# Linear attention: two biases moved into matmuls, gelu reading PSUM, and a new order of the work on all engines

## The chip, the cores and the metric

One core of one Trainium2 chip. The metric is device time in microseconds (us) of one execution, the median of the runs shown.

## The reference, cut to what matters

A chain of four layers on `x` of 8 samples, 1024 positions, width 256. The change lies in the first half of it, which the kernel computes in one stage:

```python
Q = elu(x @ Wq + bq) + 1;  K = elu(x @ Wk + bk) + 1;  v = x @ Wv + bv
KV = sum_s(K * v);  Ksum = sum_s(K);  Z = 1 / (Q * Ksum + 1e-6)
x1 = layernorm(x + gelu((Q * KV * Z) @ Wo + bo))
x2 = layernorm(x1 + real(ifft(fft(x1) @ w)) + bias)   # fft, w, ifft are one real 256x256 matrix, wm
kqv = x2 @ W_kqv                                      # for the causal attention that follows
```

After it come the causal attention, an attention over samples, a routed mixture of experts and a last layernorm, which are not touched.

## The kernel before

The stage is `linear_attention_and_spectral`. It treats one sample per **turn** (eight turns, `turn(i, ...)`), and a turn has ten **slots** (`SLOTS`). In slot s each engine runs its own list of steps, in the order that the table `ORDER` gives for it, and every step does nothing in slots where it has no work. Engines meet only through semaphores; each engine takes its instructions strictly in the order written. `front(i + 1, s)` of the next sample runs inside the slots of sample i, by the table `FRONT`.

The steps of a turn, p being one of four pairs of 128-position tiles:

- *project_out* (TensorE, L340, slot p): the attention output times Wo, into `o_bank` (one PSUM bank). *add_bias* (VectorE, L535): `pre = o_bank + bo`, which frees the bank. *gelu* (ScalarE, L445): `g = gelu(pre)`.
- *residual_1* (VectorE, L565, slot p+1): `h = g + xs`, then the statistics (`residual_stats`, L523). *rstd_1* (GpSimd, L629): `inverse_std`, two small operations. *norm_x1* (VectorE, L544, slot p+2): `x1`. *x1_and_bias* (GpSimd, L622): `x1b = x1 + bias`.
- *turn_x1* (TensorE, L351, slot p+2): transposes x1 into `t_bank`, the one bank that all transposes share; *copy_x1* (ScalarE, L437) copies it to `x1t`. *times_m* (TensorE, L355, slot p+3): x1 times wm, into `m_bank`, one bank.
- *residual_2* (VectorE, L573, slot p+3): `h2 = m_bank + x1b`, which frees `m_bank`, then statistics. *rstd_2* (GpSimd, L633). *norm_x2* (VectorE, L553, slot p+4): `x2s`. *turn_x2* (TensorE) and *copy_x2* (ScalarE), slot p+4.
- *project_next* (TensorE, L371, slots 6 to 9 by the table `NEXT`): twelve units of 512 columns (eight of keys and queries, four of values) into two banks in turn. For keys and queries ScalarE writes the high bf16 part (*next_parts*, L453), VectorE the rest and the middle part (*next_rests*, L580), GpSimd the low part (*next_lows*, L637), and SyncE sends the three parts out. `parts` and `rest` have two buffers (`n % 2`), so ScalarE waits at L470 for the transfer of two units before.
- *front*: k, v and q units of the next sample (L311 on TensorE, L411 on ScalarE, L491 on VectorE one slot later). A q unit on VectorE is L496, L512, L515, L518 (reciprocal) and L520; the four of them (q4 to q7) are in slots 6 to 9.

Fp32 matmuls of 128x512 or 2 of 128x256 are one unit each below. Exp (L422) and gelu (L451) need different ScalarE tables, so an `ACT_TABLE_LOAD` stands between them.

Of the kernel before, what the change touches and what calls it, by code (L numbers as in the profile page):

```python
# [14 lines left out]
P = 128  # L15
# [90 lines left out]
def linear_attention_and_spectral(nc, xT, x, wq, bq, wk, bk, wv, bv, wo, bo2, bias2, w_kqv, ident, spectral, x2,  # L106
# [38 lines left out]
    with ExitStack() as ctx:  # L145
# [31 lines left out]
        pre = sb("pre", [P, 2, 2, D])  # L177
# [3 lines left out]
        x1b = sb("x1b", [P, NT, D])  # L181
        h2 = sb("h2", [P, NT, D])
# [7 lines left out]
        parts = sb("parts", [P, 2, 3, 512], BF16)  # L190
        rest = sb("rest", [P, 2, 512])
# [15 lines left out]
        o_added = sig("o_added", NPAIR, 1)  # L207
# [6 lines left out]
        x1b_done = sig("x1b_done", NPAIR)  # L214
# [3 lines left out]
        h2_done = sig("h2_done", NPAIR, 1)  # L218
# [34 lines left out]
        def _(sp):  # L253
# [10 lines left out]
            for k in range(2):  # L264
                sp.sem_inc(split_out[k].sem, split_out[k].start)
# [7 lines left out]
            def turn(i, more_x, more_xt):  # L273
# [6 lines left out]
                for n, (kind, half, c) in enumerate(SPLIT_ORDER):  # L280
                    if n == 4:
# [12 lines left out]
                        "o r p s -> p (o r) s"), parts[:, n % 2]).then_inc(split_out[n % 2].sem, 16)  # L294
# [8 lines left out]
            for k in range(2):  # L303
                sp.wait_ge(split_out[k].sem, split_out[k].at(N - 1, 3))

        @block.tensor
        def _(pe):
            pe.wait_ge(consts.sem, 12 * 16)
            pe.sem_inc(m_ready.sem, m_ready.start)
# [29 lines left out]
            def turn(i, next_front):  # L339
                def project_out(s):  # L340
                    if s < NPAIR:
                        p = s
                        pe.wait_ge(vp_done.sem, vp_done.at(i, (2 * p // 4) * 2 + 1))
                        pe.wait_ge(o_added.sem, o_added.at(i, p - 1))
                        for t in (2 * p, 2 * p + 1):
                            for k in range(DC):
                                mm = pe.matmul(o_bank[:, (t % 2) * D:(t % 2) * D + D], vp[:, k, t * P:t * P + P],
                                               w["o"][:, k, :], start=(k == 0), stop=(k == DC - 1))
# [53 lines left out]
        def _(act):  # L402
# [33 lines left out]
            def turn(i, next_front):  # L436
# [2032 lines left out]
```

## Time and profile before

| | us |
|---|---|
| median of 3 runs | 3351.65 (3351.07 to 3353.39) |
| the profiled execution | 3349.64 |
| its span, first to last instruction | 3347.8 |
| the stage of the change, in the span | 23.4 to 699 |
| TensorE busy, VectorE busy (whole span) | 2826.6, 2471.8 |
| mean granted TensorE clock | 0.903 |

A row of a timeline gives the start, the busy time, the engine, the line and what was written from what, and in brackets how long the engine was idle before it and who released it. A matmul row shows the duration to its last result; the next unit starts earlier, as units are pipelined. "PEclk" is the TensorE clock granted, 1.00 being 2.4 GHz and 0.50 being 1.2 GHz.

### The profile page before, as it was taken

What the parts mean: (1) busy time and instruction counts of PE and PEld (TensorE: products, weight loads), DVE (VectorE), ACT (ScalarE), POOL (GpSimd) and SP (SyncE); (2) the same over time, 40 slices, a digit from 0 to 9 for tenths busy, and PEclk for the clock granted to TensorE, in tenths of its full rate; (3) what the DMA queues carried; (4) which work ended last, traced back from release to release, by engine and by line L of the source; (5) the groups of instructions that cost most, each with busy time, mean ns of one, the idle gap of its engine ahead of it and who ended that gap; (6) DMA issues with size and microseconds to landing.
All of it is one profiled execution on the core that took longest, in us unless ns stands there. A gap on an engine that the chain in (4) does not pass through costs nothing. (4 is left out here: it accounts for less than half of the span.)

```text
span 3347.8 us, 47605 instructions
## 1 busy us (share of the span) xinstructions
PE 2826.6 (84%) x16804; PEld 1845.9 (55%) x16836; DVE 2471.8 (74%) x5355; ACT 1355.8 (40%) x2077; POOL 1443.6 (43%) x1584
## 2 busy tenths in 40 slices
PE   5888888769999999999956787534999999999992
PEld 2544544424444444444423555422889999999982
DVE  4888888768888888888717988757675666666663
ACT  2444444326666666666634444200221212222123
POOL 0223333312433432443338888613455555555434
PEclk8999999869999999999977777655999999999996
DMA  2222223274544454544211222221343343333226
GB/s 86 101 101 101 101 101 113 85 152 86 97 87 89 86 101 78 99 99 69 53 61 62 75 79 88 65 66 55 57 70 58 58 72 70 60 61 69 47 33 213
DMA packets 205407, 276.62 MB, mean 83 GB/s; under 512 B 39441, under 2 KB 162834, under 8 KB 201746
## 3 DMA queue, kind: packets, MB, share of 16 engines
q1 hardware_dynamic: 174450, 230.96, 26.7%
q0 software_dynamic: 30720, 42.62, 8.5%
q8 instruction: 134, 2.20, 0.3%
q14 instruction: 103, 0.84, 0.1%
HBM read 164.11 MB, written 109.40 MB: 82 GB/s over the span
## 5 line engine op out<-in xcount | busy, mean ns | idle before, releaser
L990 ACT ACTIVATE b_pt<-b_s 128x1024 f32<-128x1024 f32 (+3 forms) x768 | 603.7, 811 | 345.7 <-PE b_s L938 270.9
L1016 DVE TENSOR_REDUCE b_cmax<-b_ring 128x1 f32<-128x512 f32 (+2 forms) x704 | 464.6, 686 | 73.4 <-PE b_ring L895 54.1
L2200 ACT ACTIVATE e_hid<-e_h 128x512 f32<-128x512 f32 x320 | 192.0, 600 | 755.4 <-PE e_h L2158 722.4
L895 PE MATMUL b_ring<-b_aug_k,b_aug_q 108*128 108x512 bf16 (+3 forms) x1536 | 453.4, 336 | 44.1 <-DMA b_aug_k<-d_split 24.6
L2117 POOL DMA_INDIRECT d_rows_all<-e_out,e_row x160 | 264.8, 1655 | 287.1 <-DVE e_out L2262 250.5
L938 PE MATMUL b_s<-b_aug_q,b_aug_k 111*128 111x512 bf16 (+3 forms) x1280 | 382.1, 317 | 1.1 <-ACT b_pt L990 0.9
L2172 PE MATMUL e_o<-e_w_high,e_hid_high 128*128 128x256 f32 x1280 | 362.0, 283 | 0.0
L2172 PE MATMUL e_o<-e_w_low,e_hid_high 128*128 128x256 f32 x1280 | 361.6, 283 | 0.0
L2172 PE MATMUL e_o<-e_w_high,e_hid_low 128*128 128x256 f32 x1280 | 358.9, 280 | 0.0
L1124 POOL TENSOR_SCALAR_AFFINE_SELECT b_pt<-b_pt 128x512 f32<-128x512 f32 x256 | 162.6, 635 | 436.0 <-ACT b_pt L990 436.0
L1013 DVE CUSTOM_DVE_ANT_0 b_ring<-b_ring,b_mask_f 128x384 f32<-128x384 f32 (+1 forms) x512 | 314.7, 636 | 31.3 <-PE b_ring L895 25.4
L957 PE MATMUL b_av<-b_pt,b_v 128*32 128x512 f32 (+3 forms) x3072 | 327.3, 498 | 2.6 <-POOL b_pt L1124 2.6
L2262 DVE TENSOR_SCALAR e_out<-e_o,e_weight 128x256 f32<-128x256 f32 x160 | 70.0, 479 | 291.2 <-PE e_o L2172 291.1
L2158 PE MATMUL e_h<-e_xt_high,e_w_high 128*128 128x512 f32 x640 | 257.6, 402 | 0.0
L2158 PE MATMUL e_h<-e_xt_low,e_w_high 128*128 128x512 f32 x640 | 254.2, 397 | 0.0
L2158 PE MATMUL e_h<-e_xt_high,e_w_low 128*128 128x512 f32 x640 | 254.0, 397 | 0.0
L2172 PEld LDWEIGHTS e_o<-e_w_high,e_hid_low 128*128 128x128 f32 x1280 | 243.5, 190 | 0.0
L2230 DVE TENSOR_TENSOR e_hid_low<-e_hid,e_hid_high 128x512 fp32r<-128x512 f32 x320 | 223.0, 697 | 24.9 <-issue 1.3
L2172 PEld LDWEIGHTS e_o<-e_w_low,e_hid_high 128*128 128x128 f32 x1280 | 240.2, 188 | 1.7
L2172 PEld LDWEIGHTS e_o<-e_w_high,e_hid_high 128*128 128x128 f32 x1280 | 239.4, 187 | 1.8
L936 PE MATMUL b_s<-b_aug_q,b_aug_k 128*128 128x128 bf16 x1024 | 223.2, 222 | 1.0 <-ACT b_pt L990 0.8
L2105 POOL DMA_INDIRECT e_rows<-d_xw,e_token x160 | 182.9, 1143 | 70.2 <-issue 37.8
(241 smaller groups left out, 5637.4 us busy)
## 6 DMA issues: line engine op xcount, KB each, us to landing
d_split<-a_parts SPq DMA_DIRECT2D x64, 384.0 KB, 2.6
b_aug_q<-d_split SPq DMA_DIRECT2D x192, 128.0 KB, 4.3
b_aug_k<-d_split SPq DMA_DIRECT2D x192, 128.0 KB, 6.9
d_v<-a_vs SPq DMA_DIRECT2D x8, 2048.0 KB, 6.3
b_v<-d_v SPq DMA_DIRECT2D x16, 1024.0 KB, 10.6
e_w_full<-in_w SPq DMA_DIRECT2D x16, 1024.0 KB, 5.5
a_xt<-in_xT SPq DMA_DIRECT2D x8, 1024.0 KB, 7.1
a_xs<-in_x SPq DMA_DIRECT2D x8, 1024.0 KB, 5.4
```

What stands on the lines that cost most here:

```text
L895: mm = pe.matmul(own, q[0:SCORE_ROWS, hd, t * P:t * P + P], k[0:SCORE_ROWS, hd, 512 * kc:512 * kc + n_keys], start=n_keys > P, stop=not di ...
L936: mm = pe.matmul(s_bank[pair][:, hh, 0:P], keys, queries[:, 0:P], start=True, stop=True)
L938: mm = pe.matmul(s_bank[pair][:, hh, past:n], keys[0:ROWS], queries[0:ROWS, past:n], start=True, stop=True)
L957: mm = pe.matmul(av_bank[hh * VW:hh * VW + VW, lo - 512 * c:512], v[h % 2][:, j, g * G + hh, :], pt[:, k % 3, hh, 0:n], start=(j == 0), st ...
L990: act.activation(pt[:, k % 3, 2 * pair:2 * pair + 2, 0:n], s_bank[pair][:, :, 0:n], ACT.Exp).then_inc(exp_done.sem, 1)
L1013: dve.tensor_tensor_reduce(scores, scores, mask_f[:, 512 - n_keys:512], 1.0, -3e38, ALU.add, ALU.max, cmax[:, g, h0, t, kc:kc + 1]).then_i ...
L1016: dve.tensor_reduce(cmax[:, g, h0:h0 + heads, t, kc], by_head, AX.X, ALU.max).then_inc(ring_read.sem, 1)
L2117: pool.indirect_dma_start(rows_all, bass.IndirectOffsetOnAxis(ap=row[:, u % RING, a:a + 1], axis=0), out[:, u % 2, a, :], None, bounds_che ...
L2158: mm = pe.matmul(h_bank[n % H_BANKS][:, :], w[:, k, f * P:f * P + P], x[:, u % 2, k, :], start=(m == 0), stop=(m == len(terms) - 1))
L2172: mm = pe.matmul(o_bank[pair][:, (a % 2) * D:(a % 2) * D + D], h[:, u % 2, f, a * P:a * P + P], w[:, f, :], start=(m == 0), stop=(m == len ...
L2200: act.activation(hid[:, n % HID, :], h_bank[n % H_BANKS][:, :], ACT.Gelu).then_inc(gelu_done.sem, 1)
L2230: return dve.tensor_tensor(low, full, high, ALU.subtract)
```

## The change

- **Bias bo** is no longer added by VectorE: *add_bias* and `pre` are gone. At the start the bias is split into three bf16 rows (`bias_rows`), and each *project_out* begins with one bf16 matmul of 128x512, a matrix of ones times `bias_rows["o"]`, that starts the accumulation.
- **Bias and x1 of the second residual** go the same way: wm gets the identity added once, and each *times_m* begins with a matmul of `bias_rows["m"]`. `h2`, `x1b` and their steps are gone. Statistics and *norm_x2* read `m_bank` itself, so the bank is held until *norm_x2* is done.
- **gelu** reads `o_bank` and frees it; it stands first in ScalarE's slot.
- **h = g + xs** moves to GpSimd (*residual_1*), and so does the bf16 middle part (a copy ahead of the low part).
- `parts` and `rest` have four buffers, with four `split_out` semaphores.
- **ORDER** is new on four engines. Ahead of everything VectorE prepares the bias rows, and TensorE waits for it (`consts_set`).

```diff
     ORDER = {
-        "tensor": ("project_out", "front", "times_m", "turn_x1", "turn_x2", "project_next"),
-        "scalar": ("front", "copy_x1", "gelu", "copy_x2", "next_parts"),
...
+        "tensor": ("project_out", "front", "turn_x1", "turn_x2", "project_next", "times_m"),
+        "scalar": ("gelu", "front", "copy_x1", "copy_x2", "next_parts"),
...
@@ tensor
             pe.wait_ge(consts.sem, 12 * 16)
+            pe.wait_ge(consts_set.sem, consts_set.at(0))
...
-                        pe.wait_ge(o_added.sem, o_added.at(i, p - 1))
+                        pe.wait_ge(gelu_done.sem, gelu_done.at(i, p - 1))
+                        pe.matmul(o_bank[:, :], ones_b[:, :], bias_rows["o"][:, :], start=True, stop=False)
...
-                        pe.wait_ge(h2_done.sem, h2_done.at(i, p - 1))
+                        if i or p:
+                            pe.wait_ge(x2_done.sem, x2_done.at(i, p - 1))
+                        pe.matmul(m_bank[:, :], ones_b[:, :], bias_rows["m"][:, :], start=True, stop=False)
@@ scalar
-                        act.wait_ge(o_added.sem, o_added.at(i, p))
+                        act.wait_ge(o_ready.sem, o_ready.at(i, p))
 
                         act.wait_ge(h_done.sem, h_done.at(i, p - 2))
-                        act.activation(g[:, p % 2], pre[:, p % 2], ACT.Gelu_apprx_tanh).then_inc(gelu_done.sem, 1)
+                        act.activation(g[:, p % 2].rearrange("p t d -> p (t d)"), o_bank[:, :],
+                                       ACT.Gelu_apprx_tanh).then_inc(gelu_done.sem, 1)
...
-                            act.wait_ge(split_out[n % 2].sem, split_out[n % 2].at(i, n // 2 - 1))
-                            act.activation(parts[:, n % 2, 0, :], next_bank[at % 2][:, :], ACT.Copy,
+                            act.wait_ge(split_out[n % 4].sem, split_out[n % 4].at(i, n // 4 - 1))
+                            act.activation(parts[:, n % 4, 0, :], next_bank[at % 2][:, :], ACT.Copy,
@@ vector
+            for k in range(DC):
+                dve.tensor_tensor(w["m"][:, k, k * P:k * P + P], w["m"][:, k, k * P:k * P + P], eye[:], ALU.add)
...
+            for k, full in (("o", bo_b), ("m", bias_b)):
+                full = full[:].rearrange("p t d -> p (t d)")
+                for part in range(3):
+                    dve.drain()
+                    dve.tensor_copy(bias_part[:, part], full)
+                    dve.drain()
+                    dve.tensor_copy(bias_rows[k][32 * part:32 * part + 1, :],
+                                    bias_part[32 * part:32 * part + 1, part])
+                    if part < 2:
+                        dve.tensor_tensor(bias_rest[:, part], full, bias_part[:, part], ALU.subtract)
+                        full = bias_rest[:, part]
+            dve.drain()
+            dve.sem_inc(consts_set.sem, 1)
...
                         for t in (2 * p, 2 * p + 1):
-                            ins = dve.tensor_scalar(x2s[:, t, :], h2[:, t, :], mv[:, 1, t, 0:1], rstd[:, 1, t:t + 1],
-                                                    ALU.subtract, ALU.mult)
+                            ins = dve.tensor_scalar(x2s[:, t, :], m_bank[:, (t % 2) * D:(t % 2) * D + D],
+                                                    mv[:, 1, t, 0:1], rstd[:, 1, t:t + 1], ALU.subtract, ALU.mult)
...
+                def stats_2(s):
                     if 0 <= s - 3 < NPAIR:
                         p = s - 3
                         dve.wait_ge(m_ready.sem, m_ready.at(i, p))
-                        dve.wait_ge(x1b_done.sem, x1b_done.at(i, p))
-                        residual_stats(1, p, h2, m_bank[:, :].rearrange("p (t d) -> p t d", t=2), x1b, h2_done)
+                        moments(1, p, lambda t: m_bank[:, (t % 2) * D:(t % 2) * D + D])
@@ gpsimd
+                def residual_1(s):
+                    if 0 <= s - 1 < NPAIR:
+                        p = s - 1
...
+                        pool.wait_ge(gelu_done.sem, gelu_done.at(i, p))
                         hp = slice(2 * p, 2 * p + 2)
-                        pool.tensor_tensor(x1b[:, hp, :], x1[:, hp, :], bias_b[:], ALU.add).then_inc(x1b_done.sem, 1)
+                        pool.tensor_tensor(h[:, hp, :], g[:, p % 2], xs[:, hp, :], ALU.add).then_inc(h_done.sem, 1)
...
-                        pool.wait_ge(middle_done.sem, middle_done.at(i, n))
-                        pool.tensor_tensor(parts[:, n % 2, 2, :], rest[:, n % 2, :], parts[:, n % 2, 1, :],
+                        pool.wait_ge(rest_done.sem, rest_done.at(i, n))
+                        pool.tensor_copy(parts[:, n % 4, 1, :], rest[:, n % 4, :])
+                        pool.drain()
+                        pool.tensor_tensor(parts[:, n % 4, 2, :], rest[:, n % 4, :], parts[:, n % 4, 1, :],
                                            ALU.subtract).then_inc(split_done.sem, 1)
```

How the instructions stand, at the three places on which the prediction rests. First **TensorE in slot 5 of a turn**, before: the q4 unit (`a_act`), *times_m* of pair 2 (`a_mb`), then the transposes of x1 pair 3 and x2 pair 1 (`a_t`).

```order
L324 MATMUL a_act<-a_xt,a_wq 128x512 [waits a_er_ready]
L324 MATMUL a_act<-a_xt,a_wq 128x512
L362 MATMUL a_mb<-a_wm,a_x1t 128x256 [waits a_h2_done,a_turned_read]
L362 MATMUL a_mb<-a_wm,a_x1t 128x256 x3
L336 MATMUL a_t<-a_eye,a_x 128x128 [waits a_turned_read,a_x1_done]
L336 MATMUL a_t<-a_eye,a_x 128x128 x3
L336 MATMUL a_t<-a_eye,a_x2s 128x128 [waits a_turned_read,a_x2_done]
L336 MATMUL a_t<-a_eye,a_x2s 128x128 x3
```

And now (line numbers of the changed kernel):

```order
L323 MATMUL a_act<-a_xt,a_wq 128x512 [waits a_er_ready]
L323 MATMUL a_act<-a_xt,a_wq 128x512
L335 MATMUL a_t<-a_eye,a_x 128x128 [waits a_turned_read,a_x1_done]
L335 MATMUL a_t<-a_eye,a_x 128x128 x3
L335 MATMUL a_t<-a_eye,a_x2s 128x128 [waits a_turned_read,a_x2_done]
L335 MATMUL a_t<-a_eye,a_x2s 128x128 x3
L361 MATMUL a_mb<-a_bias_rows_m,a_ones_b 128x512 [waits a_x2_done,a_turned_read]
L364 MATMUL a_mb<-a_wm,a_x1t 128x256 x4
```

*times_m* moved behind both transposes, and it waits for x2 of the pair before instead of for h2.

**VectorE from the end of the q4 unit (slot 6) to norm_x2 of pair 3 (slot 7)**, before:

```order
L520 SCALAR_TENSOR_TENSOR a_vp<-a_q_t,a_kv,a_z_t 128x512
L525 TENSOR_TENSOR a_h<-a_mb,a_x1b 128x512 [waits a_x1b_done,a_m_ready]
L528 BN_STATS a_st<-a_h 128x6 x2
L531 BN_AGGR a_mv<-a_st 128x2 x2
L588 SCALAR_TENSOR_TENSOR a_rest<-a_next,a_parts 128x512 [waits a_split_done,a_high_done]
L592 CAST a_parts<-a_rest 128x512
L588 SCALAR_TENSOR_TENSOR a_rest<-a_next,a_parts 128x512 [waits a_split_done,a_high_done]
L592 CAST a_parts<-a_rest 128x512
L561 TENSOR_SCALAR a_x2s<-a_h,a_mv,a_rstd 128x256 [waits a_rstd_done1]
```

And now (line numbers of the changed kernel):

```order
L545 SCALAR_TENSOR_TENSOR a_vp<-a_q_t,a_kv,a_z_t 128x512
L598 SCALAR_TENSOR_TENSOR a_rest<-a_next,a_parts 128x512 [waits a_split_done,a_high_done] x2
L550 BN_STATS a_st<-a_mb 128x6 [waits a_m_ready]
L550 BN_STATS a_st<-a_mb 128x6
L553 BN_AGGR a_mv<-a_st 128x2 x2
L574 TENSOR_SCALAR a_x2s<-a_mb,a_mv,a_rstd 128x256 [waits a_rstd_done1]
```

The statistics moved behind the rests, directly ahead of the norm that needs their result; the add and the two casts are gone.

**GpSimd, the same place** (slot 5's *rstd_2* to slot 7), before, and then now:

```order
L615 TENSOR_SCALAR a_var<-a_mv 128x2 [waits a_mv_done1]
L618 TENSOR_TENSOR a_rstd<-a_var,a_neg_half 128x2 [waits a_eps_added1]
L615 TENSOR_SCALAR a_var<-a_mv 128x2 [waits a_mv_done1]
L618 TENSOR_TENSOR a_rstd<-a_var,a_neg_half 128x2 [waits a_eps_added1]
L643 TENSOR_TENSOR a_parts<-a_rest,a_parts 128x512 [waits a_middle_done] x8
```

```order
L624 TENSOR_SCALAR a_var<-a_mv 128x2 [waits a_mv_done1]
L627 TENSOR_TENSOR a_rstd<-a_var,a_neg_half 128x2 [waits a_eps_added1]
L654 CAST a_parts<-a_rest 128x512 [waits a_rest_done]
L656 TENSOR_TENSOR a_parts<-a_rest,a_parts 128x512
L654 CAST a_parts<-a_rest 128x512 [waits a_rest_done]
L656 TENSOR_TENSOR a_parts<-a_rest,a_parts 128x512
L624 TENSOR_SCALAR a_var<-a_mv 128x2 [waits a_mv_done1]
L627 TENSOR_TENSOR a_rstd<-a_var,a_neg_half 128x2 [waits a_eps_added1]
```

The last *rstd_2* of the turn, for pair 3, now stands behind two casts and two subtractions.

## Rows read from the trace of the kernel before

**Rows 1.** Windows: stretch, busy us (x instructions) of PE, PEld, DVE, ACT, POOL; PEclk, DMA, GB/s.

```profile
394.36:473.26 78.90, 64.86 (x209) 38.40 (x208) 64.72 (x119) 37.13 (x58) 23.68 (x28) 0.94 0.31 108
...
420.00:434.30 14.30, 10.55 (x47) 7.24 (x46) 12.24 (x33) 8.95 (x14) 6.77 (x9) 1.00 0.25 74
...
473.26:550.51 77.25, 62.99 (x210) 37.13 (x209) 63.19 (x117) 37.14 (x58) 23.71 (x28) 0.96 0.29 104
```

**Rows 2.** Groups on VectorE in the turn 394.36 to 473.26.

```profile
L592 DVE CAST a_parts<-a_rest 128x512 bf16<-128x512 f32 x8 | 4.4, 553 | 0.7
...
L525 DVE TENSOR_TENSOR a_h<-a_g,a_xs 128x512 f32<-128x512 f32 x4 | 2.7, 685 | 0.0
...
L541 DVE TENSOR_TENSOR a_pre<-a_o,a_bo_b 128x512 f32<-128x512 f32 x4 | 2.7, 664 | 0.0
```

**Rows 3.** Timeline of TensorE in the same turn.

```profile
394.36 1.89 PE L347 MATMUL a_o<-a_wo,a_vp 128*128 128x256 f32 x8
396.09 1.88 PE L324 MATMUL a_act<-a_xt,a_wk 128*128 128x512 f32 x4
...
446.26 1.12 PE L336 MATMUL a_t<-a_eye,a_x2s 128*128 128x128 f32 x4 [5.76 <-DVE a_x2s L561]
...
452.90 3.69 PE L383 MATMUL a_next<-a_w_next,a_x2t 128*128 128x256 f32 x16 [0.19 <-DVE a_rest L588]
...
468.05 5.38 PE L383 MATMUL a_next<-a_w_next,a_x2t 128*128 128x256 f32 x16 [2.10 <-DVE a_rest L588]
473.26 1.89 PE L347 MATMUL a_o<-a_wo,a_vp 128*128 128x256 f32 x8
```

**Rows 4.** Timeline of VectorE in the same turn.

```profile
410.41 0.75 DVE L528 BATCH_NORM_STATS2 a_st<-a_h 128x6 f32<-128x256 f32 x2
411.24 0.25 DVE L531 BATCH_NORM_AGGREGATE a_mv<-a_st 128x2 f32<-128x6 f32 x2
...
420.82 1.75 DVE L561 TENSOR_SCALAR a_x2s<-a_h,a_mv,a_rstd 128x256 f32<-128x256 f32 x2
...
433.67 0.74 DVE L561 TENSOR_SCALAR a_x2s<-a_h,a_mv,a_rstd 128x256 f32<-128x256 f32 x2 [1.14 <-POOL a_rstd L618]
434.32 0.42 DVE L496 TENSOR_SCALAR a_e_t<-a_e_t 128x512 f32<-128x512 f32 x1
...
440.27 0.68 DVE L525 TENSOR_TENSOR a_h<-a_mb,a_x1b 128x512 f32<-128x512 f32 x1
...
446.13 0.41 DVE L496 TENSOR_SCALAR a_e_t<-a_e_t 128x512 f32<-128x512 f32 x1
...
455.20 1.48 DVE L512 SCALAR_TENSOR_TENSOR a_q_t<-a_e_t,a_r_t 128x512 f32<-128x512 f32 x1
```

**Rows 5.** Timeline of GpSimd in the same turn.

```profile
420.83 1.27 POOL L627 TENSOR_TENSOR a_x1b<-a_x,a_bias_b 128x512 f32<-128x512 f32 x1
...
453.35 1.16 POOL L643 TENSOR_TENSOR a_parts<-a_rest,a_parts 128x512 bf16<-128x512 f32 x1 [7.29 <-DVE a_parts L592]
```

**Rows 6.** Timeline of ScalarE in the same turn.

```profile
404.48 1.28 ACT L422 ACT_TABLE_LOAD   x1
405.78 0.63 ACT L422 ACTIVATE a_e_t<-a_n_t 128x512 f32<-128x512 f32 x1
```

**Rows 7.** Groups on GpSimd and TensorE, whole span.

```profile
L895 PE MATMUL b_ring<-b_aug_k,b_aug_q 108*128 108x512 bf16 (+3 forms) x1536 | 453.4, 336 | 44.1 <-DMA b_aug_k<-d_split 24.6
...
L1124 POOL TENSOR_SCALAR_AFFINE_SELECT b_pt<-b_pt 128x512 f32<-128x512 f32 x256 | 162.6, 635 | 436.0 <-ACT b_pt L990 436.0
```

**Rows 8.** Timeline, the start of the stage and the last turn.

```profile
34.61 0.20 ACT L408 ACTIVATE a_minus_bk<-a_bk 128x2 f32<-128x2 f32 x1 [9.70 <-DMA a_eye<-in_ident]
...
37.24 3.78 PE L324 MATMUL a_act<-a_xt,a_wk 128*128 128x512 f32 x4 [16.84 <-DMA a_xt<-in_xT]
...
651.90 3.22 PE L362 MATMUL a_mb<-a_wm,a_x1t 128*128 128x256 f32 x8 [1.77 <-DVE a_h L525]
...
657.22 1.89 PE L362 MATMUL a_mb<-a_wm,a_x1t 128*128 128x256 f32 x8
```

More of the change, by code:

```diff
@@ L133, in linear_attention_and_spectral @@
     ORDER = {
-        "tensor": ("project_out", "front", "times_m", "turn_x1", "turn_x2", "project_next"),
-        "scalar": ("front", "copy_x1", "gelu", "copy_x2", "next_parts"),
-        "vector": ("front_k", "norm_x1", "norm_x2", "front_q", "residual_1", "residual_2", "next_rests", "add_bias"),
-        "pool": ("x1_and_bias", "rstd_1", "rstd_2", "next_lows"),
+        "tensor": ("project_out", "front", "turn_x1", "turn_x2", "project_next", "times_m"),
+        "scalar": ("gelu", "front", "copy_x1", "copy_x2", "next_parts"),
+        "vector": ("norm_x2", "norm_x1", "front_k", "stats_1", "front_q", "next_rests", "stats_2"),
+        "pool": ("residual_1", "rstd_1", "next_lows", "rstd_2"),
     }
@@ L189, in linear_attention_and_spectral @@
         x2t = sb("x2t", [P, DC, S])
-        parts = sb("parts", [P, 2, 3, 512], BF16)
-        rest = sb("rest", [P, 2, 512])
+        parts = sb("parts", [P, 4, 3, 512], BF16)
+        rest = sb("rest", [P, 4, 512])
         vs = sb("vs", [P, 2, NT, HH, VW])
@@ L263, in _ @@
             sp.sem_inc(v_out.sem, v_out.start)
-            for k in range(2):
+            for k in range(4):
                 sp.sem_inc(split_out[k].sem, split_out[k].start)
@@ L302, in _ @@
             sp.wait_ge(v_out.sem, v_out.at(N - 1))
-            for k in range(2):
-                sp.wait_ge(split_out[k].sem, split_out[k].at(N - 1, 3))
+            for k in range(4):
+                sp.wait_ge(split_out[k].sem, split_out[k].at(N - 1, 1))
         @block.tensor
@@ L363, in times_m @@
                                                x1t[:, p % 2, k, (t % 2) * P:(t % 2) * P + P], w["m"][:, k, :],
-                                               start=(k == 0), stop=(k == DC - 1))
+                                               start=False, stop=(t % 2 == 1 and k == DC - 1))
                         mm.then_inc(m_ready.sem, 1)
@@ L521, in front, with moments @@
                                                  z_t[:, n % 2, :], ALU.mult, ALU.mult).then_inc(vp_done.sem, 1)
-            def residual_stats(which, p, dst, a, c, done):
-                hp = slice(2 * p, 2 * p + 2)
-                dve.tensor_tensor(dst[:, hp, :], a, c[:, hp, :], ALU.add).then_inc(done.sem, 1)
-                dve.drain()
+            def moments(which, p, src):
                 for t in (2 * p, 2 * p + 1):
-                    dve.bn_stats(st[:, t, which, :], dst[:, t, :])
+                    dve.bn_stats(st[:, t, which, :], src(t))
                 dve.drain()
@@ L606, in _ @@
             pool.sem_inc(split_done.sem, split_done.start)
+            pool.sem_inc(h_done.sem, h_done.start)
             pool.memset(neg_half[:, :], -0.5)
```

61 lines of the change are left out of this document (24 added, 37 removed).

## The prediction

> **What bounds the kernel now.** I read the windows first [rows 1]. A usual turn takes 78.9 us; VectorE is busy for 64.7 of them and TensorE for 64.9, so neither is full. In five of the seven turns that carry a next sample the period is 78.9 to 79.3, in two 77.3. I cut a turn at three marks: TensorE's first *project_out* (394.36), VectorE's start on q4 (434.32) and TensorE's unit v0 of project_next (452.90), up to the next first *project_out* (473.26) [rows 3, 4]. The three parts are 39.96, 18.58 and 20.36 us. In the first, the chain runs through all engines, pair by pair. In the second, VectorE works without a gap (q4, residual, rests, norm, q5) and TensorE waits 5.76 us for x2 of pair 3. In the third, TensorE's v2 and v3 units wait 2.10 us for a rest, which waits for ScalarE, which waits for the transfer that must free `parts`; after the gap the clock is at half, which is why the 2 units take 5.38 us instead of 3.69 [rows 3].
>
> **What is removed.** VectorE loses four residual adds with 2.7 us, four others of the same size, four *add_bias* with 2.7, and eight casts with 4.4: 12.5 us of 64.7 per turn [rows 2]. If VectorE set the pace alone, that would be 100 us over eight turns. I don't count it so: in-order steps on a chain give back only what the chain waits for. So I walk one turn by the new order, with the old durations, time 0 being the first *project_out*, the clock full.
>
> **Part one, to q4.** A unit of TensorE takes 1.73 from start to start [rows 3]; *project_out* and *times_m* get one bf16 matmul of 512 columns more. The stage has no bf16 matmul; in a later one those of about 108x512 take 0.336 on average, at mixed sizes and clocks [rows 7]. I take 0.2, between 0 and 0.34: eight are 1.6 per turn, on TensorE, which has 14 idle, and the chain gets one per step. Gelu frees bank o at 2.9, before the second *project_out* wants it at 5.4. ScalarE: gelu first means a table load ahead of each gelu and one ahead of each of the exps k0 to k3, eight a turn against six, at 1.28 [rows 6]. gelu 0 ends at 2.9, exp k0 at 7.1, gelu 1 at 9.1, exp k1 at 12.3, gelu 2 at 14.2, exp k2 at 17.9: it gates VectorE's k units. After each GpSimd *rstd_1* GpSimd goes straight on to *residual_1* of the next pair, whose gelu is done by then, in the same moment in which VectorE starts *norm_x1*. What such a meeting costs stands in the trace: the norm pair that started 0.01 us from GpSimd's add took 1.75 instead of 0.74 [rows 4, 5]. So norm_x1 of pairs 0 and 1 cost 1.0 more each, and k1 and k2 end at 15.1 and 21.1. Times_m of pair 0 is ready at 21.9, its statistics at 23.3, pair 1's result at 30.6.
>
> From there each slot is one closed cycle, because `m_bank` is now held until norm_x2 is done and *times_m* stands behind both transposes: statistics 1.1 (0.75 and 0.25 with gaps), rstd 1.14, norm_x2 0.9, norm_x1 0.74 [rows 4], transposes 0.7, copy 0.6, the second transposes 0.6 up to the next start, times_m 2.1: 8.0 us. Before, a slot there took 14.3 us for two [rows 1] with VectorE busy for 12.2 of them. So pair 2's result is ready at 38.6, and q4 starts 3.2 later (statistics, rstd, norm), at 41.8 instead of 39.96: **+1.9**. TensorE has then only some 9 us of work in the 16 us from 25 to 41, in gaps of up to 2.5 us. Half clock costs 1.33 on a times_m (3.22 against 1.89) and 0.5 on each four transposes (1.12 against 0.63) [rows 3, 8], 2.3 together; before, the same place fell to half clock in some turns only. I take 1.3, between 0 and 2.8. Part one: **+3.2** (0 to +5).
>
> A rule of the Trainium skill (SBUF — State Buffer, Who interferes with whom) says that a VectorE operation in a 2-port mode or with two SBUF inputs and a GpSimd operation lock each other out, first come first served, and that one with at most one SBUF input outside those modes does not contend. The 1.75 us agree. By the rule norm_x2, reading PSUM, is safe where it was hit before; I had already left it at 0.9.
>
> A second rule (ScalarE: Activation LUTs, What ACT_TABLE_LOAD costs) gives a switch 1.28 us plus a drain of 1.38. Here exp starts 1.30 after its load starts [rows 6], so the trace shows no drain. By the page the two added loads would cost 2.7 more per turn, by the row nothing more.
>
> **Part two, q4 to v0.** q4 takes 5.95 (434.32 to 440.27) [rows 4], two rests 0.75 each, statistics 1.1. But GpSimd now has two casts and two subtractions ahead of *rstd_2* of pair 3. A subtraction is 1.16 [rows 5]; a GpSimd cast of 128x512 isn't in the trace. Below, the nearest is the one-input 128x512 operation with 0.635 [rows 7], above, the two-input one with 1.16; I take 0.64, as its inputs are one. From the first rest (6.65 after q4's start): two times 0.64 + 0.1 + 1.16, then 1.1 for rstd: 11.5; norm_x2 0.9: q5 starts 12.4 after q4, before 11.81 [rows 4]. q5 and a rest are 6.7: 19.1 against 18.58: **+0.5** (0 to +1.6). All of VectorE's saving of 3 us there is eaten by the wait for GpSimd.
>
> **Part three, v0 to the next turn.** With four buffers the wait for the transfer is gone, and TensorE runs nine units back to back, 15.4. Against it: q6 meets GpSimd's parts of q5's rests. One such meeting shows before, 1.48 instead of 0.69 [rows 4]; now with twice the GpSimd work up to three operations of q6 can be hit, 2.4 us, of which 1.2 reach TensorE through the rest that it waits for: 16.6. Before it was 20.36 in five turns and 18.7 in the two short ones, 19.9 on average: **-3.3** (-4.5 to -1.5).
>
> **Sum.** Per turn +0.4; seven turns **+3**. The start: constants are there at 34.6 and TensorE started at 37.24 [rows 8]. Now VectorE first does two adds of a 128x128 square, six casts (0.43 uncontended, the 553 of the row being a mean with contention), six one-row copies, four subtractions (0.69) with drains, in line: about 8.6 us, to 43.2: **+6** (5 to 8), and everything behind it moves. Last turn: there is no front, and a slot is shorter before, 5.3 from times_m of pair 2 to that of pair 3 [rows 8], than the closed cycle of 8.0; two such slots give +5.4, GpSimd's queue +1, half clock +1.5, the transfer and its clock -3.5: **+4.5** (0 to +9). Together +13.5 on the profiled 3349.64: **3363**. The median of the runs is 2 above the profiled one, less than the size of anything here.
>
> **The rivals.**
>
> 1. *VectorE was the pace after all* (faster). If part one stays at its 39.96, because the transposes, copy and times_m of a slot hide behind k3 and the statistics as they do now, the turn is 2.8 shorter: seven turns -20, the start +6, the last turn 0: 3336. For it speaks that VectorE is busy 12.2 of 14.3 us in slots 4 and 5 [rows 1] and loses 4 of them. Against it, TensorE can't start times_m before norm_x2 of the pair before, so the loop of 8.0 us exists whatever VectorE's load is. It decides where a slot's cycle is under 7.2 us.
> 2. *The exchange comes out even* (no change). The chain as walked, but at full clock: per turn -0.9, seven -6, the start +6, last turn +3: 3353.
> 3. *GpSimd and the clock* (much slower). If the cast costs 1.16 and half clock falls into every slot of part one: per turn +3.6, 25 in all, start 7, last turn 7: 3389. For it: the two units after the 5.76 us gap already run at half clock in each turn.
> 4. That the change doesn't do what it says: bank o is freed earlier (gelu instead of an add behind q7), but bank m later, by rstd and norm. Its price is in the cycle above.
>
> **The numbers.** A measurement of this kernel can tell 0.2%, 6.7 us, from no change. My forecast with rival 3 behind it has 0.58 (slower), rival 2 has 0.22, rival 1 has 0.20. The range goes from 3337, where rival 1 lies, to 3388, just below rival 3.
>
> **What would show it.** Marks at 43, 19 and 16.6 us in a turn. VectorE's row of norm_x2 idle for about 1.1 us behind GpSimd in slots 4 to 6 and 3 us in slot 7, and statistics from `m_bank` idle behind TensorE. Norm_x1 pairs of 1.7 us. No wait of ScalarE for a transfer. First TensorE unit of the stage at 43. VectorE near 52 us busy per turn. I would be wrong if times_m of pairs 1, 2 and 3 follow each other in under 7 us, if the GpSimd cast is far from 0.64, or if the clock in part one stays at 1.00 throughout.

## The result, and the profile after

| | before | after |
|---|---|---|
| median of the runs, us | 3352.19 (3348.49 to 3356.63, 17 runs) | 3359.58 (3354.22 to 3361.92, 17 runs) |
| span of the profiled execution | 3347.8 | 3359.1 |
| mean granted clock | 0.903 | 0.904 |
| first *project_out* of the stage | 71.35 | 79.14 |
| turns of samples 1 to 6, each | 78.47 | 77.54 |
| last turn, to the next stage's first matmul | 86.66 | 96.27 |

The ratio is 1.0019, with a 95% interval of 1.0012 to 1.0027: 7 us slower, at the edge of what can be told from no change. The spans differ by 11.3, and the three lower rows say where they lie: +7.8 before the first turn, -7.1 in seven turns (-1.5 in the first, -5.6 in the six others), +9.6 in the last turn, and +1.0 behind the stage. A change with eight fewer casts, eight fewer adds and four fewer bias adds on VectorE in each turn gained less than 1 us in a turn and lost 17 at the two ends.

The windows of the profile after: stretch, busy us of PE, PEld, DVE, ACT, POOL, then PEclk, DMA share, GB/s. First a turn whose first part runs at full clock, and its three parts; then the first part of another turn with 0.6 us more behind it (q4 starts there at 362.21); then the last turn.

```profile
398.03:474.08 76.05, 63.72 (x213) 37.77 (x216) 53.81 (x99) 39.57 (x61) 27.24 (x37) 0.98 0.32 111
398.03:438.93 40.90, 34.43 (x124) 21.04 (x125) 26.80 (x68) 27.39 (x38) 12.20 (x19) 1.00 0.24 91
438.93:458.12 19.19, 13.38 (x38) 6.93 (x38) 15.18 (x21) 6.02 (x10) 4.48 (x7) 0.91 0.12 41
458.12:474.08 15.96, 15.91 (x52) 9.80 (x54) 11.83 (x13) 6.16 (x14) 10.56 (x12) 1.00 0.75 246
...
319.69:362.80 43.11, 36.57 (x128) 22.66 (x130) 27.33 (x69) 27.90 (x38) 12.21 (x19) 0.96 0.22 86
...
630.47:702.00 71.53, 50.58 (x166) 33.01 (x166) 26.89 (x59) 15.96 (x30) 26.90 (x37) 0.83 0.24 89
```

Against [rows 1], VectorE went from 64.7 us busy to 53.8, and the turns became 0.9 us shorter on average: VectorE's load was not the pace. TensorE's timeline of the turn that starts at 398.03:

```profile
398.03 1.89 PE L347 MATMUL a_o<-a_wo,a_vp 128*128 128x256 f32 x8
...
417.71 1.89 PE L364 MATMUL a_mb<-a_wm,a_x1t 128*128 128x256 f32 x8
...
425.69 0.38 PE L361 MATMUL a_mb<-a_bias_rows_m,a_ones_b 128*128 128x512 bf16 x1
425.90 1.89 PE L364 MATMUL a_mb<-a_wm,a_x1t 128*128 128x256 f32 x8
...
431.75 0.66 PE L335 MATMUL a_t<-a_eye,a_x 128*128 128x128 f32 x4 [2.24 <-DVE a_x L562]
433.18 0.63 PE L335 MATMUL a_t<-a_eye,a_x2s 128*128 128x128 f32 x4 [0.78 <-ACT a_x1t L435]
433.86 1.89 PE L364 MATMUL a_mb<-a_wm,a_x1t 128*128 128x256 f32 x8
...
451.48 1.12 PE L335 MATMUL a_t<-a_eye,a_x2s 128*128 128x128 f32 x4 [4.66 <-DVE a_x2s L574]
...
458.11 3.69 PE L385 MATMUL a_next<-a_w_next,a_x2t 128*128 128x256 f32 x16 [1.01 <-DVE a_rest L598]
```

*times_m* of pairs 0, 1 and 2 start 8.19 and 7.96 us apart: this is the closed cycle. In the kernel before, the distances in this turn are 5.99 and 6.71. VectorE's timeline of the same turn shows its other half:

```profile
409.14 1.68 DVE L562 TENSOR_SCALAR a_x<-a_h,a_mv,a_rstd 128x256 f32<-128x256 f32 x2 [1.15 <-POOL a_rstd L627]
...
427.83 0.76 DVE L550 BATCH_NORM_STATS2 a_st<-a_mb 128x6 f32<-128x256 f32 x2 [3.31 <-PE a_mb L364]
...
430.06 0.99 DVE L574 TENSOR_SCALAR a_x2s<-a_mb,a_mv,a_rstd 128x256 f32<-128x256 f32 x2 [1.14 <-POOL a_rstd L627]
430.97 0.73 DVE L562 TENSOR_SCALAR a_x<-a_h,a_mv,a_rstd 128x256 f32<-128x256 f32 x2
...
438.93 0.42 DVE L521 TENSOR_SCALAR a_e_t<-a_e_t 128x512 f32<-128x512 f32 x1
...
450.43 0.99 DVE L574 TENSOR_SCALAR a_x2s<-a_mb,a_mv,a_rstd 128x256 f32<-128x256 f32 x2 [3.28 <-POOL a_rstd L627]
```

VectorE waits 3.31 us for *times_m* and 1.14 for rstd, then makes *norm_x2* and *norm_x1*, and TensorE waits for both before it reaches the next *times_m*. In slot 7 it waits 3.28 for rstd of pair 3, which stands on GpSimd behind two casts and two subtractions. GpSimd's timeline has the cast that no row of before had, 0.61:

```profile
445.63 0.61 POOL L654 CAST a_parts<-a_rest 128x512 bf16<-128x512 f32 x1 [7.65 <-DVE a_rest L598]
446.38 1.15 POOL L656 TENSOR_TENSOR a_parts<-a_rest,a_parts 128x512 bf16<-128x512 f32 x1
```

The start, VectorE's first step on the constants and TensorE's first matmul of the stage, and *times_m* in the last turn:

```profile
36.95 0.49 DVE L499 TENSOR_TENSOR a_wm<-a_wm,a_eye 128x128 f32<-128x128 f32 x2 [7.94 <-DMA a_eye<-in_ident]
...
45.48 3.42 PE L323 MATMUL a_act<-a_xt,a_wk 128*128 128x512 f32 x4 [24.97 <-DVEq L513]
...
644.02 1.89 PE L364 MATMUL a_mb<-a_wm,a_x1t 128*128 128x256 f32 x8
...
653.10 3.33 PE L364 MATMUL a_mb<-a_wm,a_x1t 128*128 128x256 f32 x8 [0.22 <-issue]
...
663.59 3.21 PE L364 MATMUL a_mb<-a_wm,a_x1t 128*128 128x256 f32 x8
...
675.70 1.89 PE L364 MATMUL a_mb<-a_wm,a_x1t 128*128 128x256 f32 x8
```

In the last turn the distances are 9.1, 10.5 and 12.1 us, where the trace of before has 3.0, 6.3 and 5.3 (starts at 642.60, 645.61, 651.90 and 657.22).

### The profile page after: what moved, and what is told of

Same layout as the page of the kernel before. It is cut to its first block and busy times, and to the rows that moved or that the text cites. A ratio compares the mean times of both kernels' runs of the same rounds, so it can differ in the third digit from the quotient of the medians.

```text
span 3359.1 us, 47533 instructions
## 1 busy us (share of the span) xinstructions
PE 2833.1 (84%) x16845; PEld 1851.7 (55%) x16900; DVE 2395.9 (71%) x5216; ACT 1372.8 (41%) x2091; POOL 1474.0 (44%) x1648
```

## The experiments

The sections below are grouped by what they settle; the numbers are those of this table. "Turn" is the mean of the six middle turns, "last" the last turn up to the next stage's first matmul, both from the profiled execution; a ratio is to the kernel before, as it ran beside the experiment (medians 3351.9 to 3354.4). The turns of a kernel are not all alike: in the changed kernel two of the six take 76.05 and have no *times_m* at half clock, the four others take 77.7 to 78.7 and have one. How many fall there differs between executions, so differences of the mean turn under some 0.7 us are not read by themselves.

| | median us | ratio (95%) | start | turn | last |
|---|---|---|---|---|---|
| before | 3352.2 | | 71.35 | 78.47 | 86.66 |
| after | 3359.6 | 1.0019 (1.0012 to 1.0027) | 79.14 | 77.54 | 96.27 |
| 1 before, four buffers | 3325.7 | 0.9921 (0.9908 to 0.9934) | 72.77 | 75.18 | 85.61 |
| 2 after, *times_m* early | 3310.6 | 0.9873 (0.9859 to 0.9888) | 77.78 | 71.83 | 87.60 |
| 3 after, stats ahead of rests | 3366.8 | 1.0039 (1.0027 to 1.0051) | 77.95 | 78.89 | 95.18 |
| 4 after, wait at the first turn | 3353.5 | 0.9997 (0.9988 to 1.0005) | 73.20 | 78.03 | 95.55 |
| 5 after, two buffers | 3391.9 | 1.0115 (1.01 to 1.0129) | 79.33 | 82.25 | 96.88 |
| 6 after, last turn filled | 3359.3 | 1.0022 (1.0014 to 1.0031) | 78.15 | 77.34 | 96.81 |
| 7 after, residual early | 3355.9 | 1.0009 (1.0 to 1.0018) | 77.81 | 77.67 | 95.45 |
| 8 = 2 + 4 + 7 | 3303.8 | 0.9855 (0.9841 to 0.987) | 71.72 | 71.82 | 86.28 |
| 9 = 8 + 3 | 3299.8 | 0.9844 (0.983 to 0.9857) | 73.40 | 71.63 | 81.81 |
| 10 before, *times_m* last | 3421.3 | 1.0218 (1.0203 to 1.0232) | 72.50 | 86.27 | 100.36 |
| 11 = 2, two buffers | 3347.7 | 0.9984 (0.9975 to 0.9993) | 78.19 | 77.18 | 90.17 |
| 12 = 8, casts on VectorE | 3309.4 | 0.9875 (0.986 to 0.989) | 72.64 | 72.46 | 86.21 |

### 1. The four buffers alone, in the kernel before

```diff
-        parts = sb("parts", [P, 2, 3, 512], BF16)
-        rest = sb("rest", [P, 2, 512])
+        parts = sb("parts", [P, 4, 3, 512], BF16)
+        rest = sb("rest", [P, 4, 512])
```

with `n % 4` and four `split_out` semaphores, as in the change. To have two semaphores for this, the two `eps_added` became one, and `v_set` with ScalarE's wait for it gave way to a drain on VectorE at the start.

> The kernel before with nothing but four buffers for parts and rest (two helper semaphores are saved elsewhere, at no cost). My theory (the gain of the change is the transfer wait and the half clock behind it, 3.3 us a turn): v0 to the next project_out falls from 20.4 to about 16.5 us, seven turns -24, last turn -4, so 3324, a ratio of 0.992, faster than both kernels. Rival (VectorE's load, not the wait, sets the third part, so that the buffers help only with the casts gone): at most -8, ratio over 0.997.

It takes 3325.7 us: the buffers alone are a gain of 0.8%, 3.3 us a turn. ScalarE's copy in the kernel before, and then ScalarE's copy and TensorE's v2 unit in the trace of this run:

```profile
466.58 0.60 ACT L471 ACTIVATE a_parts<-a_next 128x512 bf16<-128x512 f32 x1 [4.21 <-DMA d_split<-a_parts]
```

```profile
450.97 0.60 ACT L470 ACTIVATE a_parts<-a_next 128x512 bf16<-128x512 f32 x1 [1.90 <-PE a_next L389]
```

```profile
452.49 3.64 PE L383 MATMUL a_next<-a_w_next,a_x2t 128*128 128x256 f32 x16
```

The wait of 4.21 us for a transfer is gone, the copy waits for TensorE, v2 follows without a gap and at full clock, where [rows 3] had 2.10 of idle time and 5.38. So everything else in the change together costs 34 us (3359.6 against 3325.7).

### 2. times_m back ahead of the transposes

```diff
-        "tensor": ("project_out", "front", "turn_x1", "turn_x2", "project_next", "times_m"),
+        "tensor": ("project_out", "front", "times_m", "turn_x1", "turn_x2", "project_next"),
```

> The changed kernel with times_m ahead of both transposes on TensorE, as before the change; m_bank is still held until norm_x2. My theory (slots 4 to 6 are one closed cycle of 8.0 us because times_m stands behind the transposes): from times_m to times_m about 5.5 to 6, q4 starts 37 us into the turn instead of 41 to 42.5, seven turns -32, last turn -6: 3321, against the kernel before 0.991. Rival (holding the bank until norm_x2 is itself what costs, or the pace is set by VectorE's q units): within 6 us of the changed kernel, 1.000 to 1.002.

One word moved in a table gives 49 us back. TensorE's timeline:

```profile
319.10 1.89 PE L364 MATMUL a_mb<-a_wm,a_x1t 128*128 128x256 f32 x8
...
324.91 1.89 PE L364 MATMUL a_mb<-a_wm,a_x1t 128*128 128x256 f32 x8
...
330.42 1.89 PE L364 MATMUL a_mb<-a_wm,a_x1t 128*128 128x256 f32 x8
...
336.44 0.38 PE L361 MATMUL a_mb<-a_bias_rows_m,a_ones_b 128*128 128x512 bf16 x1 [0.57 <-DVE a_x2s L574]
336.66 1.89 PE L364 MATMUL a_mb<-a_wm,a_x1t 128*128 128x256 f32 x8
```

The distances are 5.8, 5.5 and 6.2 instead of 8.0 and 8.2. Bank m is still held until *norm_x2* is done, and TensorE waits 0.57 us for that in one slot here. The ratio came at 0.987 where 0.991 was expected; a part of the surplus is that no *times_m* of these turns is at half clock.

### 10. times_m last, alone, in the kernel before

```diff
-        "tensor": ("project_out", "front", "times_m", "turn_x1", "turn_x2", "project_next"),
+        "tensor": ("project_out", "front", "turn_x1", "turn_x2", "project_next", "times_m"),
```

> The kernel before with one edit: TensorE's order of the changed kernel (times_m last in its slot). Bank m is still free early, with the add of x1b. Theory, the place alone closes the cycle (the transposes ahead of times_m wait for norms that stand behind the statistics of the product before): distances of 8 to 9 us between the products of a turn instead of 6.0 to 6.7, +6 to +8 us a turn, 3393 to 3413 us, ratio 1.012 to 1.018. Rival, the cycle needs bank m held until norm_x2 as well: 3350 to 3362 us.

The place alone costs 69 us, more than was expected (3393 to 3413 us): the six middle turns grew by 7.8 us each, as expected, but the first by 8.6 and the last by 13.7. Here bank m is free early, with the add of x1b, and still the distances are 9.3, 9.4 and 10.7. TensorE's timeline:

```profile
450.04 1.89 PE L362 MATMUL a_mb<-a_wm,a_x1t 128*128 128x256 f32 x8
...
458.83 0.63 PE L336 MATMUL a_t<-a_eye,a_x2s 128*128 128x128 f32 x4 [3.02 <-ACT a_x1t L433]
459.29 1.89 PE L362 MATMUL a_mb<-a_wm,a_x1t 128*128 128x256 f32 x8
...
466.21 0.66 PE L336 MATMUL a_t<-a_eye,a_x 128*128 128x128 f32 x4 [3.31 <-DVE a_x L549]
...
468.72 2.98 PE L362 MATMUL a_mb<-a_wm,a_x1t 128*128 128x256 f32 x8
```

The reason, as read from the program and these rows, is in two lists. VectorE's statistics of pair p (which wait for *times_m* of p) stand ahead of its norms of the next slot, and TensorE's transposes of those norms stand ahead of *times_m* of p+1. Together they admit one pair at a time. Only TensorE's list was tried the other way round; no run changes VectorE's half of it.

### 5 and 11. Two buffers in the changed kernel, and with times_m early

Both have the buffer lines of experiment 1 the other way round.

> The changed kernel with two instead of four buffers for the parts and rests of the next layer's products. The kernel before gained 28 us from four buffers (3325.7 against 3354.4). Theory, the buffers are what the turn's last part leans on: about as much is lost here, +3.3 to +4.5 us in each of seven turns, so 3380 to 3390 us and a ratio of 1.008 to 1.011 to the kernel before, with a wait for a part's store or for GpSimd's subtraction ahead of ScalarE's copies after v0. Rival, the closed cycle of the first six slots hides it (the units in slots 4 to 6 are far apart in the changed kernel): 3360 us, ratio 1.002.

> The changed kernel with times_m early (3310.6 us) and two buffers instead of four. Theory, buffers and cycle lie in different parts of the turn and add up: the 32 us that two buffers cost the changed kernel, so 3335 to 3347 us, ratio 0.995 to 0.998. Rival, with the cycle short the whole turn leans on the buffers: 3348 to 3360.

The first takes 3391.9 us, just above the expected range, and 4.7 us more a turn than the changed kernel. ScalarE's and TensorE's timelines near a turn's end:

```profile
492.86 0.60 ACT L474 ACTIVATE a_parts<-a_next 128x512 bf16<-128x512 f32 x1 [5.31 <-DMA d_split<-a_parts]
```

```profile
494.33 3.69 PE L385 MATMUL a_next<-a_w_next,a_x2t 128*128 128x256 f32 x16 [3.15 <-DVE a_rest L598]
```

The second takes 3347.7 us, between the two ranges: 37 above experiment 2, where adding up gives 32. So the buffers are worth 27 to 29 us in the old kernel (by its ratio, or against the kernel before that ran beside it), 32 in the changed one and 37 with the short cycle: a part that lies in another stretch of the turn and adds up, and grows a little as the rest gets shorter (3.3, 4.7 and 5.3 us a turn).

### 4. The wait for the prepared constants at the first turn

```diff
             pe.wait_ge(consts.sem, 12 * 16)
-            pe.wait_ge(consts_set.sem, consts_set.at(0))
...
+                if i == 0:
+                    pe.wait_ge(consts_set.sem, consts_set.at(0))
                 for s in range(SLOTS):
```

> The changed kernel with TensorE's wait for the bias rows moved behind the front units of the first sample, to the first turn. My theory (the start costs about 6 to 8 us): the first matmul is back at 37 to 39 us, VectorE's own preparation still delays its first unit by 2 us, so -6: 3353, against the kernel before 1.0003. Rival (the preparation on VectorE is the delay, wherever TensorE waits): -1 or less, 1.002.

As expected: TensorE's first matmul is at 39.16 instead of 45.48, the first *project_out* at 73.20 instead of 79.14, and the time 3353.5.

### 7. GpSimd's residual one slot earlier

```diff
                 def residual_1(s):
-                    if 0 <= s - 1 < NPAIR:
-                        p = s - 1
+                    if s < NPAIR:
+                        p = s
```

> The changed kernel with GpSimd's first residual one slot earlier, straight behind the gelu of the same slot, so that it no longer runs beside VectorE's norm_x1. Theory, the two stand in each other's way (1.68 us for a pair of norms against 0.74 in the kernel before): norm_x1 returns to 0.75 to 1.0 us, and since it stands in the closed cycle each turn is 0.5 to 2 us shorter, 3345 to 3356 us. Rival, the cycle runs over m_bank, norm_x2 and times_m and norm_x1 lies beside it: 3358 to 3361 us.

The collision is gone from VectorE's timeline, and the cycle in TensorE's stays at 8.2 and 8.0:

```profile
412.40 0.73 DVE L562 TENSOR_SCALAR a_x<-a_h,a_mv,a_rstd 128x256 f32<-128x256 f32 x2 [1.20 <-POOL a_rstd L627]
```

```profile
420.49 1.89 PE L364 MATMUL a_mb<-a_wm,a_x1t 128*128 128x256 f32 x8
...
428.69 1.89 PE L364 MATMUL a_mb<-a_wm,a_x1t 128*128 128x256 f32 x8
...
436.65 1.89 PE L364 MATMUL a_mb<-a_wm,a_x1t 128*128 128x256 f32 x8
```

The median falls just into the theory's range, and the interval of the ratio overlaps that of the changed kernel. The mean turn is 77.67, no shorter; but turns without a *times_m* at half clock take 75.63 instead of 76.05. The first *times_m* comes 19.26 us into the turn instead of 19.68: these 0.4 us are all that reached the chain of the 1.9 that two norms lost (1.68 to 0.73 each). So the rival is right about the cycle, which norm_x1's collision did not set, and the theory's least gain of 0.5 us a turn was nearly there.

### 3 and 9. Statistics ahead of the rests

```diff
-        "vector": ("norm_x2", "norm_x1", "front_k", "stats_1", "front_q", "next_rests", "stats_2"),
-        "pool": ("residual_1", "rstd_1", "next_lows", "rstd_2"),
+        "vector": ("norm_x2", "norm_x1", "front_k", "stats_1", "front_q", "stats_2", "next_rests"),
+        "pool": ("residual_1", "rstd_1", "rstd_2", "next_lows"),
```

> The changed kernel with stats_2 ahead of next_rests on VectorE and rstd_2 ahead of next_lows on GpSimd. My theory (norm_x2 of pair 3 waits 3.3 us because rstd_2 stands behind two casts and two subtractions): that wait falls under 0.5 us, q4 to q5 from 12.4 to about 9.5 us, of which q5 gives back about 1.2 to the port that it then shares with GpSimd; seven turns -12, last turn -2: 3345, against the kernel before 0.998. Rival (TensorE's half clock behind its gap there eats it: v0 starts no earlier): 3359, 1.002.

This missed: 7 us slower than the changed kernel, where 15 faster were expected. VectorE's timeline shows that the wait of 3.28 us is gone, and what came instead:

```profile
369.85 0.99 DVE L574 TENSOR_SCALAR a_x2s<-a_mb,a_mv,a_rstd 128x256 f32<-128x256 f32 x2
370.76 1.21 DVE L521 TENSOR_SCALAR a_e_t<-a_e_t 128x512 f32<-128x512 f32 x1
372.05 0.94 DVE L537 SCALAR_TENSOR_TENSOR a_q_t<-a_e_t,a_r_t 128x512 f32<-128x512 f32 x1
373.09 1.20 DVE L540 TENSOR_SCALAR a_z_t<-a_q_t,a_ksum 128x512 f32<-128x512 f32 x1
```

GpSimd's two casts and two subtractions (369.78 to 374.01) used to run while VectorE waited; now they run beside q5, whose three steps take 3.35 us instead of 1.59. TensorE, which had units at half clock behind its wait of 4.66, now waits at another place:

```profile
379.30 5.38 PE L385 MATMUL a_next<-a_w_next,a_x2t 128*128 128x256 f32 x16 [4.31 <-DVE a_rest L598]
```

v0 starts 17.9 us after q4 instead of 19.2, and its units are 1.7 longer at half clock (5.38 against 3.69). On average over the six turns the stretch from v0 to the turn's end takes 2.0 us more (18.3 against 16.4), and the one ahead of q4 0.7 more, as five turns have a *times_m* at half clock instead of four; the sum is the +1.35 of the table. So the rival's half clock is there, though v0 starts earlier.

The same edit on top of experiment 8:

> The combination of 3303.8 us (times_m early, earlier residual, late wait for the constants) and on top of it stats_2 ahead of the rests on VectorE with rstd_2 ahead of the parts on GpSimd, the edit that cost 7 us alone. Theory, the wait that it frees is eaten by the collision of the q chain with GpSimd's parts and by TensorE's half clock whatever the first six slots do: 3305 to 3315 us. Rival, the loss came from the unit order of the slow cycle and with times_m early the 3 us wait of slot 7 is gained in part: 3290 to 3302 us.

At 3299.8 us it is the fastest of all, 1.6% under the kernel before, in the rival's range. But hardly for the rival's reason: the turn is 71.63 against 71.82, so the freed wait is eaten there as in experiment 3 (v0 1.6 us earlier, the stretch behind it 1.4 longer), and most of the gain lies in the last turn, 81.81 against 86.28, where VectorE has no q chain for GpSimd to run into. The intervals of the two ratios overlap; the five runs of 9 (3296.1 to 3301.1) all lie below the four of 8 (3301.6 to 3304.9).

### 8. The pieces together

It has the edits of experiments 2, 4 and 7.

> The changed kernel with times_m back ahead of the transposes, the earlier residual on GpSimd, and TensorE's wait for the prepared constants moved from the kernel's start to the first turn. Theory, the three add up: 3310.6 with times_m alone, minus 6 for the start, minus 0 to 5 for the residual, so 3300 to 3305 us and a ratio of 0.984 to 0.985 to the kernel before. Rival, the cycle is no longer the pace once times_m is early, and only the start comes off: 3304 to 3306.

3303.8 us does not tell the two apart. The rows of the table do: the mean turn is the 71.8 of experiment 2 to 0.01 us, and turns of like kind are 0.2 us shorter (71.99 against 72.17), so the earlier residual adds next to nothing to a turn, and the start is 6.1 earlier.

### 6. TensorE kept busy in the last turn

In the last turn, and only there, TensorE also runs the front's products of the last `xT` into `v_bank`, which nobody reads: added work.

```diff
+            def fill(s):
+                for kind, n in front_units(s, "kvq"):
...
+                    for k in range(DC):
+                        pe.matmul(v_bank[:, :], w[kind][:, k, hc * P:hc * P + P], xt[:, k, c * 512:c * 512 + 512],
+                                  start=(k == 0), stop=(k == DC - 1))
```

> The changed kernel, and in the last turn TensorE also runs the front's products of the last xT, which nobody reads, into the front's v bank. They are added work: 48 matmuls of 0.22 to 0.33 us, placed in slots where TensorE waits. Theory, the low granted clock is what stretches the last turn (0.83, from cycles of 8.0 to cycles of 9.1 and 10.5): the clock returns to 0.95 or more, the last turn falls from 72 to 63 to 68 us, and the kernel takes 3350 to 3355 us. Rival, the cycle is stretched by the waits themselves: the last turn stays at 72 us or grows by the added products, 3360 to 3368 us.

The windows and a *times_m*:

```profile
628.01:699.00 70.99, 63.16 (x211) 37.98 (x210) 26.08 (x59) 15.52 (x29) 25.77 (x36) 0.95 0.23 86
```

```profile
664.01 3.62 PE L364 MATMUL a_mb<-a_wm,a_x1t 128*128 128x256 f32 x8
```

The clock rose from 0.83 to 0.95 and the time did not move: 3359.3 us lies above the theory's 3350 to 3355 and just under the rival's 3360 to 3368. The added products are 12 units that start 1.72 us apart where they follow each other, some 21 us of work, more than was expected. The three distances of *times_m* are 8.0, 9.1 and 11.1 instead of 9.1, 10.5 and 12.1, 3.6 us less; but the first *times_m* comes 19.0 us into the turn instead of 13.6, as the filling stands ahead of it. The third distance still has a *times_m* at half clock (3.62). The experiment doesn't separate the two cleanly: the 3.6 us may be the clock's share of the last turn's loss, its size stays open, and they can't be bought back this way.

### 12. The casts back on VectorE

```diff
+                        dve.drain()
+                        dve.tensor_copy(parts[:, n % 4, 1, :], rest[:, n % 4, :]).then_inc(rest_done.sem, 1)
...
-                        pool.tensor_copy(parts[:, n % 4, 1, :], rest[:, n % 4, :])
-                        pool.drain()
```

> The combination of 3303.8 us with the cast of each rest back on VectorE, as in the kernel before (0.43 us beside 0.61 on GpSimd). Theory, in slot 7 norm_x2 waits 2.9 us for rstd_2, which stands on GpSimd behind two parts of 1.85 us each: without the casts these end 1 to 1.5 us earlier, the wait falls to 1 to 2 us and each turn by 0.5 to 1.2 us: 3295 to 3301 us. Rival, the casts lie on VectorE's path between the q units (0.43 to 0.82 us each, two ahead of each unit) and take it back: 3302 to 3310 us.

The wait in slot 7 fell as expected, from 2.93 to 1.26:

```profile
417.28 0.99 DVE L575 TENSOR_SCALAR a_x2s<-a_mb,a_mv,a_rstd 128x256 f32<-128x256 f32 x2 [1.26 <-POOL a_rstd L629]
```

and still the turn grew by 0.64 us, to 72.46. The four casts of the two q slots (0.43, 0.84, 0.43, 0.43) are on VectorE's path: q5 starts 11.8 us after q4 instead of 12.4, but v0 only 0.1 earlier, and the stretch from v0 to the turn's end takes 17.2 instead of 16.5, as TensorE waits there for VectorE's casts (0.69 and 0.28 in this turn). No *times_m* of the middle turns is at half clock in either, and all four runs (3306.2 to 3311.4) lie above the four of experiment 8. The rival holds; the move of the casts in the change is worth 0.6 us a turn, where the cycle is short.

## What the prediction had right and what it had wrong, point by point

The forecast was 3363 against the profiled 3349.64, so +13, and the measured difference is +7 between the medians and +11 between the spans: slower, as forecast. That the number came so near is luck in part, as misses of opposite sign cancel: the seven turns gave -7 where +3 was forecast, but the last turn cost 9.6 instead of 4.5 and the start 7.8 instead of 6. The sign comes from the two ends of the stage, and the terms were sized as follows.

- **Part one** (forecast 43.1: 41.8 at full clock and 1.3 for half clock): 40.90 at full clock in two of the six turns and 42.5 to 42.6 in four, where a *times_m* is at half clock; 42.0 on average. A closed cycle of the forecast length is there: 8.2 and 8.0, against 8.0 (its terms add up to 7.9). The first cycle was the mis-sized one, 8.2 where the walk had 8.7 (21.9 to 30.6), and the walk's first product was 0.3 late. The bias row's matmul delays its group by 0.21 to 0.22, forecast 0.2. Exp and gelu start 1.29 to 1.30 after their table loads start (402.99 and 404.29), as in [rows 6], so no drain shows. The half clock costs 1.6 in a turn that has it, 1.1 on average.
- **The reason given for the cycle** was half wrong. The prediction names two causes together, bank m held until *norm_x2*, and *times_m* behind both transposes, and against rival 1 it says that the loop of 8.0 us exists because TensorE can't start *times_m* before *norm_x2* of the pair before. Experiment 10 has the second without the first and costs 69 us; experiment 2 has the first without the second and has distances of 5.5 to 6.2, with 0.57 of waiting. It is the place in TensorE's list that makes the cycle. Rival 4, too, put the price on the bank.
- **The collisions of norm_x1 with residual_1** (1.0 us each) are seen as forecast, at 1.68. They were counted on the way to the first product, where experiment 7 finds 0.4 us.
- **Part two** (forecast 19.1): 19.17 or 19.18 in all six turns. q5 starts 12.4 after q4 as forecast, the cast is 0.61 for 0.64, and VectorE's saving is eaten by the wait for GpSimd.
- **Part three** (forecast 16.6): 16.0 in three turns, 16.6 and 17.0 in the others, 16.4 on average. Its two terms were both off: nine units back to back take 16.0 (15.91 of 15.96 us busy) instead of 15.4, and the meetings of q6 with GpSimd cost TensorE 0 to 1.0 instead of 1.2. The gain of 3.3 that was put down to the four buffers is what they give alone in experiment 1, 3.3.
- **The sum of a turn** was therefore -0.9 instead of +0.4, seven turns -7 instead of +3: the -0.9 that rival 2 had, though not for its reason, a full clock. The prediction's count of turns is also off by one: four, not five, of the seven take 78.9 to 79.3, and the first takes 87.6, to which its terms were applied all the same (it became 1.5 shorter).
- **The start** (forecast +6): +8.2 to the first matmul. The preparation takes 8.2, as against 8.6; but the constants landed at 36.95 instead of 34.61 in this execution, and 2.3 of the 8.2 are that. In experiments 2, 3 and 7, with the same preparation, they landed at 35.3 to 35.4 and the first matmul was at 43.8 to 44.0.
- **The last turn** (forecast +4.5, bound 9): +9.6. The term of two slots of 8.0, +5.4, is the one mis-sized most; there are three distances of 9.1, 10.5 and 12.1, together 17.1 us more than before, two of them behind a *times_m* at half clock (3.33 and 3.21), and the last with two units of project_next (4.6 us) ahead of *times_m* in TensorE's list. The stretch from the last *times_m* to v0 then takes 12.2 us instead of 16.6, as these two units are done, the one from v0 to the next stage 3.7 less, for which -3.5 was forecast, and the first *times_m* comes 0.7 later.
- **Rival 1**, VectorE as the pace, is out: VectorE lost 11 us a turn and the turn followed with 1. **Rival 3** needed a cast of 1.16 and half clock in every slot; neither is there. With one step at its old place the same edits are 1.3% faster than the kernel before (experiment 2).

## What to carry to other kernels

When work is taken off an engine and its order is changed in the same edit, time the order alone: here the buffers gained 0.8%, the other edits without the new place another 0.5% (experiments 1 and 2), and the place of one step cost all of that and a little more. To find such a place, write for every engine which step waits for the previous round, and look whether the producer of the next round stands behind consumers of those results on two engines at once; a distance of 8 us between steps of 2 us with all engines partly idle is its mark. And walk the last and first rounds apart from the others: they have other work to hide behind.

## What the runs showed of the hardware

- Beside GpSimd's adds, casts and subtractions some of VectorE's steps on SBUF grew: the q unit's three short ones from 0.42 to 1.21, from 0.69 to 0.94 or 1.50 and from 0.49 to 1.20, a pair of norms from 0.73 to 1.68, and GpSimd's own cast from 0.61 to 0.81 or 1.07 and subtraction from 1.16 to 1.42. The norm that reads PSUM took 0.99 at the same time (369.85 in experiment 3), as it does alone, the reciprocal kept its 3.35, and the statistics their 0.75. The Trainium skill (SBUF — State Buffer, Who interferes with whom) says that VectorE instructions with at most one SBUF input outside the 2-port modes don't contend with GpSimd; these rows agree for the norm from PSUM. A norm from PSUM is dearer by itself, though: 0.99 for a pair against 0.73 from SBUF.
- A bf16 matmul of 128x512 ahead of an fp32 group takes 0.38, but the next group starts 0.21 after it (425.69 and 425.90): an add of a bias row costs TensorE 0.2 us.
- A higher granted clock that is bought with added products gained nothing: 0.83 to 0.95 in the last turn (experiment 6), with the same time.
